# Attention scores in 32x64 TensorE tiles without their masked quarter, and the second group's tokens swapped in halves

## What was changed

- The score matmul of a chunk, group and pair (128 keys, 256 columns) becomes two: one for the early 64 keys with all queries of both heads (256 columns), one for the late 64 keys with the late 64 queries alone (128 columns). Each writes 64 partitions, that is a 32x64 tile. For group 0 the early keys go to partitions 0 to 63 and the late ones to 64 to 127; for group 1 the other way round. The quarter that isn't written keeps what the bank held, and the mask sets it to zero.
- Values, the transposed keys and the mask must then have the halves of each chunk swapped for group 1. The values of group 1 are computed from a copy of x^T with swapped halves, made on the host and loaded once more for each sequence (`x_w`, 512 KB); so a projection of 256 output columns becomes two of 128 with different weights. ScalarE swaps the keys of group 1 in the copy that precedes the transposing DMA, in two instructions instead of one. The mask grows from 128x128 to 128x2x256.
- In the opening a strip becomes two matmuls of 64 keys, both with 256 columns.

```diff
+S = P // 2
-        causal = sb("causal", [P, P])
+        causal = sb("causal", [P, G, 2 * P])
+        xw_sb = sb("xw_sb", [P, G, T])
@@ SyncE
             def load_x(b):
                 for d in range(G):
                     sp.dma_start(xt_sb[:, d, :], xt_rows[b, :, d, :]).then_inc(xt_in[d].sem, 16)
+                load_swapped(b)
+
+            def load_swapped(b):
+                sp.dma_start(xw_sb[:], xw_rows[b, :, :, :]).then_inc(xw_in.sem, 16)
@@ TensorE, project_v
+                pe.wait_ge(xw_in.sem, xw_in.at(b, 16))
                 for i in range(2):
                     c = 2 * half + i
-                    for d in range(G):
-                        mm = pe.matmul(ps[:, i * D:(i + 1) * D], xt_sb[:, d, c * P:(c + 1) * P], wv[:, d, :],
-                                       start=(d == 0), stop=(d == G - 1))
+                    for g, rows in enumerate((xt_sb, xw_sb)):
+                        for d in range(G):
+                            mm = pe.matmul(ps[:, i * D + g * P:i * D + (g + 1) * P], rows[:, d, c * P:(c + 1) * P],
+                                           wv[:, d, g * P:(g + 1) * P], start=(d == 0), stop=(d == G - 1))
@@ TensorE, turn_k (opening)
-                    for g in range(G):
-                        mm = pe.transpose(ps[:, i * D + g * P:i * D + (g + 1) * P],
-                                          kf[:, g, c * P:(c + 1) * P], ident[:])
+                    pe.transpose(ps[:, i * D:i * D + P], kf[:, 0, c * P:(c + 1) * P], ident[:])
+                for i, c in enumerate(chunks):
+                    for r in range(2):
+                        mm = pe.matmul(ps[r * S:(r + 1) * S, i * D + P:(i + 1) * D],
+                                       kf[:, 1, c * P + (1 - r) * S:c * P + (2 - r) * S], ident[:],
+                                       start=True, stop=True)
@@ TensorE, scores (loop)
-            def scores(b, f, c):
-                if c > 0:
-                    pe.wait_ge(s_done.sem, s_done.at(b, 2 * c))
-                else:
-                    pe.wait_ge(feat.sem, feat.at(b, 2 * G))
-                    pe.wait_ge(low_ready.sem, low_ready.at(f, FT))
-                    pe.wait_ge(q_split.sem, q_split.at(b, 2 * G))
-                for g in range(G):
-                    mm = strips(c, g, g)
+            def scores_free(b, f):
+                pe.wait_ge(feat.sem, feat.at(b, 2 * G))
+                pe.wait_ge(low_ready.sem, low_ready.at(f, FT))
+                pe.wait_ge(q_split.sem, q_split.at(b, 2 * G))
+            def scores(c):
+                early, late = slice(c * P, c * P + S), slice(c * P + S, (c + 1) * P)
                 for a in range(PAIRS):
                     rows = slice(2 * DH * a, 2 * DH * (a + 1))
-                    mm = pe.matmul(s_ps[:, a, half * 2 * P:(half + 1) * 2 * P], kf[rows, g, c * P:(c + 1) * P],
-                                   q_par[rows, g, :, c * P:(c + 1) * P], start=True, stop=True)
+                    for g in range(G):
+                        pe.matmul(s_ps[g * S:(g + 1) * S, a, g * 2 * P:(g + 1) * 2 * P], kf[rows, g, early],
+                                  q_par[rows, g, :, c * P:(c + 1) * P], start=True, stop=True)
+                for a in range(PAIRS):
+                    rows = slice(2 * DH * a, 2 * DH * (a + 1))
+                    for g in range(G):
+                        to = s_ps[(1 - g) * S:(2 - g) * S, a, g * 2 * P:(g + 1) * 2 * P]
+                        mm = pe.matmul(to.rearrange("p (h t) -> p h t", h=2)[:, :, S:P], kf[rows, g, late],
+                                       q_par[rows, g, :, late], start=True, stop=True)
                 mm.then_inc(s_full.sem, 1)
@@ TensorE, step
                 if att:
+                    scores_free(b, f)
                     state(b, 2)
-                    scores(b, f, 0)
+                    scores(0)
@@ TensorE, strips (opening)
+                    for r in range(2):
+                        keys = c * P + (r, 1 - r)[g] * S
+                        mm = pe.matmul(s_ps[r * S:(r + 1) * S, a, 0:2 * P], kf[rows, g, keys:keys + S],
+                                       q_par[rows, g, :, c * P:(c + 1) * P], start=True, stop=True)
@@ ScalarE, halve_k, for g == 1
+                for r in range(2):
+                    act.activation(to[:, :, :, r, :], of[:, :, :, 1 - r, :], ACT.Copy).then_inc(k_halved.sem, 1)
@@ VectorE, mask_scores
-                dve.tensor_tensor(s_sb[:, c % 2, pairs, :, :, :].rearrange("p a g h t -> p (a g h) t"),
-                                  s_ps[:, pairs, :].rearrange("p a (n t) -> p (a n) t", t=P),
-                                  causal[:].unsqueeze(1).to_broadcast([P, 2 * G * 2, P]),
+                dve.tensor_tensor(s_sb[:, c % 2, pairs, :, :, :].rearrange("p a g h t -> p a (g h t)"), s_ps[:, pairs, :],
+                                  causal[:].rearrange("p g n -> p (g n)").unsqueeze(1).to_broadcast([P, 2, G * 2 * P]),
                                   ALU.mult).then_inc(s_done.sem, 1)
```

More of the change, by code:

```diff
@@ L69, in at, with layer_kernel @@
         return b * self.per + n
-def layer_kernel(nc, x, x_t, wq_t, wk_t, wv_t, wo_t, k0, k1, k2, s_in, causal_in, blocks_in, ident_in, parity_in, out):
+def layer_kernel(nc, x, x_t, x_w, wq_t, wk_t, wv_t, wo_t, k0, k1, k2, s_in, causal_in, blocks_in, ident_in, parity_in, out):
     x_rows = x.rearrange("b (c p) d -> b p c d", p=P)
@@ L75, in layer_kernel @@
     xt_rows = x_t.rearrange("b (g p) t -> b p g t", p=P)
+    xw_rows = x_w.rearrange("b (g p) t -> b p g t", p=P)
     ctx = ExitStack()
@@ L175, in layer_kernel @@
         xt_in = [tally(f"xt_in{d}", 16) for d in range(G)]
+        xw_in = tally("xw_in", 16)
         x_in = [tally(f"x_in{c}", 16) for c in range(C)]
@@ L191, in layer_kernel @@
         kt_full = sem("kt_full")
-        k_halved = tally("k_halved", G)
+        k_halved = tally("k_halved", G + 1)
         kt_in = tally("kt_in", 16 * G)
@@ L242, in turn_k @@
                 for g in range(G):
-                    sp.wait_ge(k_halved.sem, k_halved.at(b, g + 1))
+                    sp.wait_ge(k_halved.sem, k_halved.at(b, 2 * g + 1))
                     sp.dma_start_transpose(kt_half[:, g, :, :, :].rearrange("p h c d -> p (h c) d"),
@@ L278, in _ @@
             sp.dma_start(s_raw[:], s_in).then_inc(const_in, 16)
+            load_swapped(0)
             sp.dma_start(wv[:], wv_t.rearrange("(g p) n -> p g n", p=P)).then_inc(wv_in, 16)
@@ L366, in turn_k @@
                 for i, c in enumerate(chunks):
-                    for g in range(G):
-                        mm = pe.transpose(ps[:, i * D + g * P:i * D + (g + 1) * P],
-                                          kf[:, g, c * P:(c + 1) * P], ident[:])
-                mm.then_inc(kt_full, 1)
-            def scores(b, f, c):
-                if c > 0:
-                    pe.wait_ge(s_done.sem, s_done.at(b, 2 * c))
-                else:
-                    pe.wait_ge(feat.sem, feat.at(b, 2 * G))
-                    pe.wait_ge(low_ready.sem, low_ready.at(f, FT))
-                    pe.wait_ge(q_split.sem, q_split.at(b, 2 * G))
-                for g in range(G):
-                    mm = strips(c, g, g)
-                mm.then_inc(s_full.sem, 1)
@@ L385, in strips @@
-            def strips(c, g, half):
+                    pe.transpose(ps[:, i * D:i * D + P], kf[:, 0, c * P:(c + 1) * P], ident[:])
[4 more added lines that the diff above has]
+                                       start=True, stop=True)
+                mm.then_inc(kt_full, 1)
@@ L386, in strips @@
+            def scores_free(b, f):
[4 more added lines that the diff above has]
+                early, late = slice(c * P, c * P + S), slice(c * P + S, (c + 1) * P)
                 for a in range(PAIRS):
                     rows = slice(2 * DH * a, 2 * DH * (a + 1))
-                    mm = pe.matmul(s_ps[:, a, half * 2 * P:(half + 1) * 2 * P], kf[rows, g, c * P:(c + 1) * P],
-                                   q_par[rows, g, :, c * P:(c + 1) * P], start=True, stop=True)
+                    for g in range(G):
[7 more added lines that the diff above has]
+                                       q_par[rows, g, :, late], start=True, stop=True)
+                mm.then_inc(s_full.sem, 1)
@@ L390, in strips @@
+            def strips(c, g):
+                for a in range(PAIRS):
+                    rows = slice(2 * DH * a, 2 * DH * (a + 1))
+                    for r in range(2):
+                        keys = c * P + (r, 1 - r)[g] * S
+                        mm = pe.matmul(s_ps[r * S:(r + 1) * S, a, 0:2 * P], kf[rows, g, keys:keys + S],
+                                       q_par[rows, g, :, c * P:(c + 1) * P], start=True, stop=True)
                 return mm
@@ L570, in opening_scores @@
                 pe.wait_ge(q_split.sem, q_split.at(0, 2 * (g + 1)))
-                strips(c, g, 0).then_inc(open_full, 1)
+                strips(c, g).then_inc(open_full, 1)
             def opening_weigh(c):
@@ L631, in step @@
```

(30 more changed lines are left out.)

## The computation

```python
qf = softplus(x @ Wq.T) + 1e-6          # per head, 16 features
kf = softplus(x @ Wk.T) + 1e-6
v  = x @ Wv.T
kv = kv + einsum('bhd,bhe->bhde', kt, vt)          # for each token t in order
z  = z + kt
out_t = einsum('bhd,bhde->bhe', qt, kv) / (einsum('bhd,bhd->bh', qt, z) + 1e-6)
x = layernorm(x + out @ Wo.T)
h = s0 * (concat([x, -x]) @ sign(k0)); h = relu(h) * 2
h = s1 * (h @ sign(k1));               h = relu(h) * 2
x = layernorm(x + s2 * (h @ sign(k2)))
```

## Baseline

| what | value |
|---|---|
| time, median of 3 runs | 1117.96 us (1117.43 to 1118.06) |
| the profiled execution: its own time, its span | 1117.43 us, 1115.6 us |
| TensorE matmul (PE) busy | 1096.8 us, 98% |
| TensorE weight load (PEld) busy | 651.8 us, 58% |
| VectorE (DVE) busy | 766.7 us, 69% |
| ScalarE (ACT) busy | 457.1 us, 41% |
| GpSimd (POOL) busy | 206.4 us, 18% |
| granted TensorE clock | 1.0 of full speed |
| DMA | 42.74 MB, mean 38 GB/s |

### One profiled run, no edit

The page is one execution under the profiler, slowest core; times in us unless marked ns, Lnnn a source line. Parts: engine busy times, 40 slices in busy tenths (PEclk is TensorE's granted clock), DMA queues, the critical chain, the costliest instruction groups (busy, mean ns, idle before and its releaser), DMA issues.

```text
span 1115.6 us, 21526 instructions
## 1 busy us (share of the span) xinstructions
PE 1096.8 (98%) x7885; PEld 651.8 (58%) x7885; DVE 766.7 (69%) x1374; ACT 457.1 (41%) x808; POOL 206.4 (18%) x461
## 2 busy tenths in 40 slices
PE   8899999999999999999999999999999999999998
PEld 4456556565565656656565565655656556565654
DVE  6767678576776767767666775767857677676752
ACT  6751805417153261623617145180541715326131
POOL 2511202122030210302113021120212203021011
PEclk9999999999999999999999999999999999999999
DMA  5111202011020210201112021120201102020010
GB/s 173 34 34 34 57 14 56 19 47 43 14 56 19 56 33 24 65 5 52 33 28 62 5 53 32 33 56 14 56 19 46 43 14 56 19 56 14 9 29 19
DMA packets 86302, 42.74 MB, mean 38 GB/s; under 512 B 62864, under 2 KB 82192, under 8 KB 86288
## 3 DMA queue, kind: packets, MB, share of 16 engines
q1 hardware_dynamic: 86288, 42.56, 14.3%
HBM read 19.86 MB, written 8.39 MB: 25 GB/s over the span
## 4 chain that ended last, share of the span: by engine, by line
issue 67%; PE 16%; POOL 10%; DVE 5%; ACT 1%; POOLq 1%; DVEq 0%; ACTq 0%
PE ffn_ps L495 5%; PE att_ps L342 4%; POOL zc L1098 3%; POOL rs L1112 3%; PE ffn_ps L479 2%; PE s_ps L351 2%; POOL z_low L1103 2%; POOL rs L1109 1%; DVE zc L876 1%; DVE kf L870 1%; DVE qf L870 1%; DVE y L947 1%; POOL s_sb L1144 0%; PE att_ps L514 0%; PE ffn_ps L509 0%
## 5 line engine op out<-in xcount | busy, mean ns | idle before, releaser
L479 PE MATMUL ffn_ps<-h,w 128*128 128x512 f16 x2048 | 472.5, 379 | 0.0
L479 PEld LDWEIGHTS ffn_ps<-h,w 128*128 128x128 f16 x2048 | 193.1, 98 | 235.2 <-issue 22.0
L938 DVE SCALAR_TENSOR_TENSOR h<-ffn_ps,h 128x512 f16<-128x512 f32 x192 | 128.3, 682 | 138.0 <-ACT h L722 135.1
L722 ACT ACTIVATE h<-ffn_ps 128x512 f16<-128x512 f32 x192 | 109.8, 589 | 235.7 <-PE ffn_ps L479 235.1
L883 DVE TENSOR_TENSOR s_sb<-s_ps,causal 128x1024 f32<-128x1024 f32 x120 | 143.8, 1219 | 26.2 <-PE s_ps L388 26.2
L704 ACT ACTIVATE x1p<-x 128x256 f16<-128x256 f32 x64 | 26.6, 416 | 312.8 <-DVE x L923 312.8
L1109 POOL TENSOR_TENSOR rs<-mv,consts 128x1 f32<-128x1 f32 x64 | 12.5, 196 | 637.8 <-DVE mv L909 637.8
L495 PE MATMUL ffn_ps<-w,h 128*128 128x256 f16 x1024 | 117.1, 273 | 3.4 <-DVE y L947 3.4
L890 DVE RECIPROCAL den<-den 128x256 f32<-128x256 f32 x64 | 111.7, 1745 | 7.2 <-ACT den L694 7.2
L495 PEld LDWEIGHTS ffn_ps<-w,h 128*128 128x128 f16 x1024 | 98.9, 98 | 21.0 <-DVE y L947 7.6
L896 DVE TENSOR_TENSOR attn<-att_ps,den 128x256 f32<-128x256 f32 x64 | 27.2, 425 | 78.0 <-PE att_ps L441 77.9
(11 more groups left out here) (87 smaller groups left out, 1298.1 us busy)
## 6 DMA issues: line engine op xcount, KB each, us to landing
xt_sb<-x_t_dram SPq DMA_DIRECT2D x32, 256.0 KB, 2.7
x_sb<-x_dram SPq DMA_DIRECT2D x64, 128.0 KB, 2.0
out_dram<-y SPq DMA_DIRECT2D x64, 128.0 KB, 1.7
h<-k_dram SPq DMA_DIRECT2D x1, 1024.0 KB, 8.7
x1t<-x1p SPq DMA_TRANSPOSE x64, 2.6
h<-k_dram SPq DMA_DIRECT2D x1, 512.0 KB, 4.6
kt_half<-k_half SPq DMA_TRANSPOSE x30, 2.8
wk<-wk_t_dram SPq DMA_DIRECT2D x2, 128.0 KB, 2.2
```

The costliest lines, as they stand in the source:

```text
L479: mm = pe.matmul(ps[:], w1[:, d, m * P:(m + 1) * P], h1[:, h, d, :], start=(d == 0 and h == 0), stop=(d == FT - 1 and h == 1))
L722: act.activation(to[:, 0, m, :], of, ACT.Relu).then_inc(high_ready.sem, 1)
L938: dve.scalar_tensor_tensor(out=to[:, 1, m, :], in0=of, scalar=0.0, in1=to[:, 0, m, :], op0=ALU.max, op1=ALU.subtract).then_inc(low_ready.s ...
```

## On the chip

Faster: a run takes 1.1% less time than it did.

The changed kernel takes 1105.44 us (median of 4 runs, 1105.01 to 1106.06) against 1118.01 us in the same runs of the kernel before: ratio 0.9889, 95% interval 0.9874 to 0.9904, so 12.6 us or 1.1% faster. Its profiled execution has a span of 1103.7 us where the one before had 1115.6 us.

The account below looks back on a forecast made before the run. The prediction took TensorE to bound the kernel wherever the change acts in the loop. It summed 1118 - 9.0 (scores) + 2.6 (values) = 1111.6 us and predicted 1111.5 us, range 1102 to 1120, faster with chance 0.70.

Parts of the forecast that it names:

- whatever TensorE saves moves the end nearly one for one: In the 15 loop steps TensorE bounds the kernel where the change acts, so its time changes move the end nearly one for one.
- The scores at 0.93 us a chunk, 9.0 us in all: Loop scores: a chunk falls from 1.08 to 0.93 us, saving 0.15 us in each of 60 chunks, 9.0 us.
- by columns alone: Loop scores: 67 ns an instruction becomes 34 and 17, so a chunk takes 0.54 + 0.27 = 0.81 us.
- a floor of 32 ns: Loop scores: if small-tile instructions can't be issued faster than the weighing's 32 ns, a chunk takes 1.04 us.
- The values at 0.08 us more a half, 2.6 us in all: Value projection: a half goes from 1.72 to 1.80 us, 0.08 us more in 32 halves, 2.6 us.
- the loads and the extra copy cost nothing: VectorE's mask, ScalarE's extra copy and 512 KB more loads a sequence lie beside TensorE and add nothing counted.
- The strongest way to the other side: Loop scores: one row group's column tiles don't overlap, 1.62 us a chunk, about 1153 us; slower overall got 0.14.
- The opening neither gains nor loses: Opening: its groups keep their columns and gain nothing.

## Looking back

### Why the prediction was right in direction and range, and short in size

The forecast was 1111.5 us, between 1102 and 1120 us, faster by 6.5 us; the kernel took 1105.44 us, 12.6 us less than before. The direction and the range held. The forecast gain came to about half of the measured one, and one term of the sum is behind most of that.

**The main cause of the gain.** A chunk's scores took 1.08 us before and 0.84 us after, since the fullest TensorE tile streams three quarters of the columns: two instructions of 256 and two of 128 (0.65 us) instead of four of 256 (0.86 us). Sixty chunks in the loop make 14.4 us. With the same small tiles and the same swap, but with the masked quarter computed again, a chunk took 1.05 us and the kernel 1118.84 us, the time of before. So the smaller tiles by themselves bring the end nothing once the swap is paid for; leaving out the quarter does. The whole sum from measured lengths is 1118.0 - 14.4 for the scores + 1.8 for the values (0.057 us in 32 halves) = 1105.4 us.

**That whatever TensorE saves moves the end nearly one for one: right.** A loop step shortened by 0.84 us, from 68.23 to 67.39 us, and scores and values give the same: four chunks at 0.24 us less and two halves of the values at 0.06 us more. With the late keys streamed in 64 columns instead of 128 a chunk took 0.10 us less, 6.2 us in sixty, and the kernel took 6.4 us less. VectorE's mask kept its 1219 ns, and its wait for the scores fell from 26.2 to 17.5 us.

**The scores at 0.93 us a chunk, 9.0 us in all: the step that was mis-sized.** The forecast took the middle between 0.81 us, by columns alone, and 1.04 us, by a floor of 32 ns for an instruction of a small tile that it read from the weighing. There is no such floor: the 16 late instructions of the changed kernel are through in 0.36 us, 22 ns each, and with half their columns in 0.25 us, at most 16 ns each. The first eight instructions of each chunk, one for each of the eight tiles, even start 6 to 7 ns apart. The weighing's 1.01 us is columns too: its 32 instructions lie on four tiles, eight each, and 8 x 0.112 us is 0.90 us. By that sum it takes 32 ns an instruction because four tiles work on it and not eight; no run changed the weighing itself. The price by columns was nearly right, 0.81 us against 0.84 us, in part by luck: it scaled the whole 1.08 us, with the 0.22 us for start and end in it, where only the columns shrank, and that rest came down by itself to 0.19 us. The missing 0.09 us in 60 chunks are 5.4 of the 6.1 us between forecast and result; the values, dearer in the forecast than they were, are 0.8 us.

The Trainium skill, "TensorEngine Tiling (Array Packing)", section Performance Considerations, Instruction Overhead, gives about 60 cycles of overhead for each matmul, so that one column costs as much as 60. An estimate from that page at 2.4 GHz is 25 ns. The at most 16 ns an instruction measured here, and above all the 6 to 7 ns between the starts of eight matmuls on eight tiles, show that this can't be a cost which the tiles pay one after the other.

**The values at 0.08 us more a half, 2.6 us in all: right in kind, somewhat high.** The row of the state's four matmuls of 128 columns (0.45 us) priced sixteen of them at 1.80 us; they took 1.784 us in the mean, against 1.727 us for eight of 256, so 0.06 us more a half and 1.8 us in all. With the values projected in 256 columns again a step was 0.11 us shorter (67.28 us) and the kernel took 1103.54 us, 1.9 us less. The weight loads, twice as many, did not show beyond this.

**That the loads and the extra copy cost nothing: right as far as the trace shows.** DMA moves 51.34 MB instead of 42.74 MB, and TensorE has no wait for the swapped tokens in the changed kernel. Scores and values account for the whole 0.84 us of a step, so loads and copy leave no mark in the loop. In the opening a load stood in the way once: the values' first weight load waited 0.4 us for the weights `wv`, which are now fetched behind the first swapped tokens. A kernel without the extra loads was not tried.

**The strongest way to the other side, two column tiles of one row group that don't overlap (1.62 us a chunk, 1153 us): it did not come about.** Two column tiles in turn would need 2 x 0.65 = 1.30 us for their columns alone, and a chunk took 0.84 us: eight tiles worked at a time. The Trainium skill, "TensorEngine Tiling (Array Packing)", section Tiling Modes, Key Properties, says that tiles operate independently of each other; the trace agrees: a chunk took 0.84 us whether its sixteen matmuls were given out in the changed order or group by group.

**What the forecast did not say: why the halves are swapped.** The masked quarter can be left out without any swap, extra load or split of the values. On 32x64 tiles with that alone, nothing swapped, a chunk took 1.02 us and the kernel 1114.97 us, a gain of 0.3% instead of 1.1%: the early keys of both groups then lie on the same tiles, four instructions of 256 columns each as before, while the tiles of the late keys idle half the time. The swap gives each tile one early and one late matmul. It costs some 2 us in the values and brings 60 x 0.19 = 11.2 us. The order in which the matmuls are given out, the other difference of that kernel, is not the reason: group by group and with the swap, a chunk took 0.84 us.

**The opening neither gains nor loses: right as far as the times show.** In the two profiled executions it ends 0.73 us later than before (45.07 us against 44.34 us), as the granted TensorE clock fell there for a while. That is no cost that the change brings to every execution: two of the four runs of the changed kernel had a mean granted clock of 1.000 and took 1105.01 and 1105.38 us, and the four runs of the kernel before with a mean of 1.000 took 1117.36 to 1117.78 us. Between them lie 12.0 to 12.8 us, around the 12.6 us of the fifteen steps.

### What to carry to other kernels

Price a group of matmuls on small TensorE tiles by the columns of its fullest tile, not by the number of instructions nor by the sum of columns: here 0.65 us of columns and some 0.2 us for start and end. Work that is left out pays only on the tile that is the last to finish, so balance the tiles first; a permutation of tokens that costs 2 us made the small tiles and the cut worth 14 us in the scores, where without it they were worth 3. A time per instruction read from another group carries over only if it has as many tiles at work: divide its time by the instructions of one tile and compare that with the columns before calling it a floor.

### What the runs showed of the hardware that was not expected

**A group on 32x64 tiles starts more cheaply than one on 32x128 tiles.** With the same 0.86 us of columns in the fullest tile a chunk took 1.02 us on the smaller tiles with the quarter left out but nothing swapped, and 1.05 us with swap and all columns, against 1.08 us on the larger ones. The single instructions of the traces show where: a tile's second instruction starts 0.32 us after its first on 32x128 tiles and 0.27 us after it on 32x64 tiles, where later ones follow in 0.22 us. The 0.03 us between 1.02 and 1.05 us lie at the end: there four instructions go last without the swap and eight with it, 7 ns apart. The 0.05 us between 0.32 and 0.27 us is also what the mean weight load is shorter by, 129 ns against 184 ns (the groups of weight loads of the changed kernel and of the one before):

```profile
L403 PEld LDWEIGHTS s_ps<-q_par,kf 32*64 32x64 f32 x960 | 14.0, 129 | 10.7 <-issue 8.9
```

```profile
L388 PEld LDWEIGHTS s_ps<-q_par,kf 32*128 32x128 f32 x1024 | 45.9, 184 | 15.9 <-issue 10.2 <-DVE qf L870 1.3 <-DVE s_sb L997 1.2
```

That the shorter load is the reason was not tried.

**The granted clock fell in the opening of some executions.** Stretches of the changed kernel's opening in its profiled execution (busy us of each engine, then the granted clock, DMA share and GB/s):

```profile
34.00:36.00 2.00, 1.20 (x33) 0.65 (x33) 1.42 (x2) 0.81 (x1) 2.00 (x2) 1.00 0.33 66
36.00:38.00 2.00, 2.00 (x16) 1.65 (x8) 1.42 (x3) 1.84 (x3) 1.90 (x2) 0.60 0.00 0
38.00:40.00 2.00, 2.00 (x20) 0.77 (x19) 1.34 (x6) 0.45 (x2) 0.55 (x2) 0.54 0.05 12
40.00:42.00 2.00, 0.96 (x20) 0.57 (x18) 2.00 (x3) 2.00 (x3) 1.89 (x3) 1.00 0.54 129
```

Means of 0.60 and 0.54 over 2 us are 1.2 GHz for most of them, where the stretches around stand at 2.4 GHz. The output projection there took 1.85 us from start to start, where the kernel before took 0.96 us in the same place:

```profile
36.63 1.91 PE L484 MATMUL att_ps<-wo,attn 128*128 128x256 f32 x4
38.48 1.16 PE L420 MATMUL s_ps<-q_par,kf 32*64 32x256 f32 x16
```

```profile
36.78 1.03 PE L452 MATMUL att_ps<-wo,attn 128*128 128x256 f32 x4
37.74 0.71 PE L388 MATMUL s_ps<-q_par,kf 32*128 32x256 f32 x8
```

The profiled executions of the four other kernels with the new opening fell once as well, between 34 and 40 us; the kernel before and the one without the swap, whose opening is the old one, stood at 1.00 there. That looks like a cost of the new opening, but each is a single execution. Over whole executions the changed kernel had a mean granted clock of 1.000 in two of four runs, 0.997 and 0.998 in the others; the kernel before had 1.000 in 4 of the 25 runs whose clock is known and 0.994 to 0.999 in the rest. Where in those the clock fell is not known, but a lower clock in some executions is nothing that the change brought. What sets it off stays open: from 34 to 36 us, just ahead of it, TensorE was busy for 1.20 us, and for 0.98 us in the kernel before, whose clock did not fall there.
